# Graph aggregation and a gated expert layer on eight cores: three row groups share the stream of x, the expert products come last, and the expert biases are one product per group

**Profile.** How to read it: one execution, slowest core, us unless ns; L and a number is a source line. 1 busy time by engine, 2 the same in 40 slices (tenths; PEclk the granted TensorE clock), 3 DMA queues, 4 the chain that set the end, 5 groups by cost and what they waited for, 6 DMA issues and landing times.

```text
span 118.8 us, 2426 instructions; the slowest of 8 cores (116.8 to 118.8 us)
## 1 busy us (share of the span) xinstructions
PE 108.7 (92%) x777; PEld 97.1 (82%) x777; DVE 88.9 (75%) x160; ACT 60.4 (51%) x105; POOL 38.4 (32%) x73
## 2 busy tenths in 40 slices
PE   3996899992999989999999999999999999999980
PEld 1334799981999989899999899989898899887870
DVE  1437899997997557996796799699995572665892
ACT  4047998899993999765879303620530011101200
POOL 5175667888598208203060500004100200010000
PEclk9999999999999999999999999999999999999999
DMA  1999996939598999999700000000000002000101
GB/s 50 254 214 244 359 244 237 325 64 321 164 183 258 357 312 175 348 334 377 320 18 6 0 0 0 3 6 0 0 0 0 0 6 88 0 0 3 47 0 44
DMA packets 6061, 15.92 MB, mean 134 GB/s; under 512 B 1048, under 2 KB 1560, under 8 KB 6048
## 3 DMA queue, kind: packets, MB, share of 16 engines
q1 hardware_dynamic: 6048, 15.76, 44.1%
HBM read 15.23 MB, written 0.52 MB: 133 GB/s over the span
## 4 chain that ended last, share of the span: by engine, by line
PE 33%; DMA 21%; ACT 15%; issue 12%; DVE 9%; POOL 5%; SPq 2%; DVEq 0%; ACTq 0%; POOLq 0%
DMA adj_in<-adj_shared 14%; PE bank L939 13%; ACT x_in L482 7%; DMA adj_in<-adj_late 7%; PE bank L877 5%; PE bank L879 4%; PE bank L878 4%; ACT adj_hi L473 4%; PE bank L936 2%; DVE adj_lo L626 2%; ACT w_hi L501 2%; POOL rstd L416 1%; SPq L358 1%; PE bank L881 1%; PE bank L882 1%
## 5 line engine op out<-in xcount | busy, mean ns | idle before, releaser
L877 PE MATMUL bank<-xn_hi,adj_hi 128*128 128x258 f32 x128 | 37.1, 290 | 4.7 <-DVE xn_lo L612 4.6
L879 PE MATMUL bank<-xn_hi,adj_lo 128*128 128x258 f32 x128 | 36.1, 282 | 0.0
L878 PE MATMUL bank<-xn_lo,adj_hi 128*128 128x256 f32 x128 | 35.9, 281 | 0.0
L877 PEld LDWEIGHTS bank<-xn_hi,adj_hi 128*128 128x128 f32 x128 | 24.1, 189 | 6.5 <-issue 6.2
L881 PE MATMUL bank<-xn_hi,mask 128*128 128x258 f32 x96 | 27.1, 283 | 0.0
L882 PE MATMUL bank<-xn_lo,mask 128*128 128x256 f32 x96 | 27.0, 281 | 0.0
L473 ACT ACTIVATE adj_hi<-adj_in 128x1024 fp32r<-128x1024 f32 (+1 forms) x19 | 17.4, 917 | 14.9 <-DMA adj_in<-adj_shared 7.2
L878 PEld LDWEIGHTS bank<-xn_lo,adj_hi 128*128 128x128 f32 x128 | 24.2, 189 | 0.3
L879 PEld LDWEIGHTS bank<-xn_hi,adj_lo 128*128 128x128 f32 x128 | 24.2, 189 | 0.0
L626 DVE TENSOR_TENSOR adj_lo<-adj_in,adj_hi 128x1024 fp32r<-128x1024 f32 (+1 forms) x19 | 21.1, 1108 | 2.2 <-ACT adj_hi L473 2.1
L882 PEld LDWEIGHTS bank<-xn_lo,mask 128*128 128x128 f32 x96 | 18.1, 189 | 0.0
(11 more groups left out here) (85 smaller groups left out, 134.4 us busy)
## 6 DMA issues: line engine op xcount, KB each, us to landing
adj_in<-adj_late SPq DMA_DIRECT2D x8, 512.0 KB, 11.5
x_in<-x_all SPq DMA_DIRECT2D x5, 512.0 KB, 5.1
adj_in<-adj_shared SPq DMA_DIRECT2D x5, 512.0 KB, 6.9
x_in<-w_exp SPq DMA_DIRECT2D x4, 512.0 KB, 13.3
x_in<-x_all SPq DMA_DIRECT2D x6, 256.0 KB, 7.1
adj_in<-adj_shared SPq DMA_DIRECT2D x6, 256.0 KB, 7.7
x<-x_own SPq DMA_DIRECT2D x1, 512.0 KB, 11.2
out<-x SPq DMA_DIRECT2D x4, 128.0 KB, 2.0
```

What stands on the lines that cost most here:

```text
L877: nc.tensor.matmul(agg[g][:, 0:DX], a_hi, x_hi, start=start, stop=False)
L878: nc.tensor.matmul(agg[g][:, 0:D], a_hi, x_lo, start=False, stop=False)
L879: mm = nc.tensor.matmul(agg[g][:, 0:DX], a_lo, x_hi, start=False, stop=stop)
```

**Timings so far.**

| what | value |
|---|---|
| time, median of 3 runs (lowest to highest) | 120.07 us (119.89 to 120.7) |
| time of the profiled execution | 120.3 us |
| its span on the slowest core (all cores) | 118.8 us (116.8 to 118.8) |
| TensorE matmul busy | 108.7 us (92%) |
| VectorE busy | 88.9 us (75%) |
| ScalarE, GpSimd busy | 60.4 us (51%), 38.4 us (32%) |
| first product of a tile starts | 10.90 us |
| last expert combination on VectorE starts, two taking | 115.53 us, 1.07 us |
| bytes moved | 15.92 MB, mean 134 GB/s |

**Computes.**

```python
def _layernorm(x, axis=-1, eps=1e-05): return (x - mean) / sqrt(var + eps)

# x: 4096 x 256, adj: 4096 x 4096, all f32
def gnn(cur, adj):
    mask = adj > 0
    head = mask / max(sqrt(sum(mask * mask, -1)), 1e-12)
    inc = adj + head
    return (inc @ cur) / sum(inc, -1)

def ffn(x, W_gate, b_gate, W_thr, b_thr, W_exp, b_exp):   # D = 256, E = 8 experts
    gate_logits = softmax(x @ W_gate + b_gate)
    thresholds = sigmoid(x @ W_thr + b_thr) * 0.25
    adapted = gate_logits - thresholds
    weights = adapted * (adapted >= 0)
    weights = weights / sum(weights)          # 1 where the sum is 0
    ex_out = einsum('td,edf->etf', x, W_exp) + b_exp[:, None, :]
    return einsum('etf,te->tf', ex_out, weights)

x = x + gnn(layernorm(x), adj)
x = x + ffn(layernorm(x), W_gate, b_gate, W_thr, b_thr, W_exp, b_exp)
```

**Modification.** Three groups (0, 1, 2) instead of two now take part while x streams in, in 16 chunks of 2 blocks; only the joined group 3 follows on the normalised x. The drain of the three groups (counts, degrees, sums, second normalisation) is placed beside the joined group's tiles. The 16 expert steps come after all tiles, in one row, and use five banks in turn. The bias product of every expert step goes away: the gate weights of a group are turned by TensorE, split in two parts, and multiplied with the split biases in one product of 128x256 per group, which VectorE adds to the rows. The scaled mask product is added on VectorE straight from the banks, without the scaled copy on ScalarE; the second accumulator `odd_sums` is gone, so the two experts of a step are added to the same rows one behind the other.

```diff
-SHARED = 2
...
-BATCHES = ((0, 1), (2,), (3,))
...
+SHARED = 3
+JOINED = SHARED
+CHUNK = 2
+CHUNKS = J // CHUNK
...
+RING = 24
+ADJ_RING = 4
+X_RING = 8
...
+BATCHES = (tuple(range(SHARED)), (JOINED,))
...
+TILE_LOAD_AT = (1, 3, 5, 7)
+OTHERS_LOAD_AT = 6
+OWN_LOAD_AT = 10
+W_LOAD_AT = (13, 15)
...
+SPREAD_AT = 9
+SCALE_MASK_AT = (11, 11, 13, 14)
+JOIN_AT = (12, 12, 14, 15)
...
+TURN_AT = (24, 28)
+BIAS_AFTER = (1, 1, 1, 0)
...
-        weight_n = sb("weight_n", [P, G, E])
+        weight_n = sb("weight_n", [P, G, P])
+        weight_turned = xn_lo[:, 0:G * P // D, :].rearrange("p j d -> p (j d)").rearrange("p (g i) -> p g i", i=P)
...
-        agg = [bank[0], bank[2], bank[4], bank[0]]
+        agg = [bank[0], bank[2], bank[4], bank[6]]
...
+            def load_tile(i):
+                sp.dma_start(arrived(CHUNKS + i), adj_joined[:, i, :]).then_inc(adj_landed[CHUNKS + i], 16)
...
-            for k in range(X_CHUNKS):
-                if k + 1 < X_CHUNKS:
+            for k in range(CHUNKS):
+                if k + 1 < CHUNKS:
                     load_x(k + 1)
-                first, blocks, _ = STEPS[k]
-                load_adj(k, adj_shared[:, first * SHARED * P:(first + blocks) * SHARED * P])
-                if k == OTHERS_AFTER:
+                load_adj(k)
+                if k in TILE_LOAD_AT:
+                    load_tile(TILE_LOAD_AT.index(k))
+                if k in W_LOAD_AT:
+                    load_w(W_LOAD_AT.index(k))
+                if k == OTHERS_LOAD_AT:
...
+                if k == OWN_LOAD_AT:
+                    sp.dma_start(x1[:, :, :], x_own).then_inc(own_landed, 16)
+            for q in range(len(W_LOAD_AT), W_QUARTERS):
+                load_w(q)
...
+            def weight_high(b):
+                act.wait_ge(weight_turned_once, groups_of(b).stop)
+                first, n = BATCHES[b][0], len(BATCHES[b])
+                nc.scalar.activation(weight_turned[:, groups_of(b), :],
+                                     bank[6][:, first * P:(first + n) * P].rearrange("p (g i) -> p g i", g=n), ACT.Copy
+                                     ).then_inc(weight_hi_ready, 1)
...
+            w_high(0)
+            w_high(1)
+            high(CHUNKS)
+            w_high(2)
+            high(CHUNKS + 1)
+            w_high(3)
+            high(CHUNKS + 2)
+            high(CHUNKS + 3)
+            for g in BATCHES[0]:
+                turn_high(g)
+            exponents(0)
+            choose(0)
+            turn_high(JOINED)
+            weight_high(0)
+            exponents(1)
+            choose(1)
+            weight_high(1)
...
+            def scale_mask(i):
+                dve.wait_ge(spread_ready, 1)
+                if i >= 2:
+                    dve.wait_ge(joined, i - 1)
+                along = inv_spread.unsqueeze(1).to_broadcast([P, TILE_BLOCKS, P])
+                nc.vector.scalar_tensor_tensor(blocks(scaled(i)), blocks(arrived(CHUNKS + i)), 0.0, along, ALU.is_gt, ALU.mult
+                                               ).then_inc(mask_scaled_ready, 1)
+            def join(i):
+                dve.wait_ge(mask_scaled_ready, i + 1)
+                nc.vector.tensor_tensor(arrived(CHUNKS + i), arrived(CHUNKS + i), scaled(i), ALU.add).then_inc(joined, 1)
...
+            def bound_counts():
+                dve.wait_ge(step_done, CHUNKS)
+                for g in BATCHES[0]:
+                    nc.vector.tensor_scalar(count_least[:, g:g + 1], agg_m[g][:, D:D + 1], NORM_EPS ** 2, None, ALU.max
+                                            ).then_inc(bounded, 1)
+            def counts():
+                for g in BATCHES[0]:
+                    nc.vector.tensor_copy(count[:, g:g + 1], agg_m[g][:, D:D + 1]).then_inc(counted, 1)
+            def degrees():
+                dve.wait_ge(counted, SHARED)
+                dve.wait_ge(inverse_ready, 1)
+                for g in BATCHES[0]:
                     nc.vector.scalar_tensor_tensor(degree[:, g:g + 1], count[:, g:g + 1], inv_norm[:, g:g + 1],
                                                    agg[g][:, D:D + 1], ALU.mult, ALU.add).then_inc(degree_ready, 1)
...
+            def inverse_degrees():
+                dve.wait_ge(degree_ready, SHARED)
+                groups = groups_of(0)
                 nc.vector.reciprocal(inv_degree[:, groups], degree[:, groups]).then_inc(inv_degree_ready, 1)
-                dve.wait_ge(scaled_ready, groups.stop)
-                for i, g in enumerate(BATCHES[b]):
-                    nc.vector.tensor_tensor(agg_sum[:, i, :], agg[g][:, 0:D], agg_sum[:, i, :], ALU.add
-                                            ).then_inc(drained, 1)
...
+            def add_first(g):
+                if g == 0:
                     dve.wait_ge(own_landed, 16)
-                for i, g in enumerate(BATCHES[b]):
-                    aggregate = agg[g][:, 0:D] if g == JOINED else agg_sum[:, i, :]
-                    nc.vector.scalar_tensor_tensor(x1[:, g, :], aggregate, inv_degree[:, g:g + 1], x1[:, g, :],
...
+            def add_masked(g):
+                dve.wait_ge(masked_scale_ready, 1)
+                dve.wait_ge(added_first, g + 1)
+                nc.vector.scalar_tensor_tensor(x1[:, g, :], agg_m[g][:, 0:D], masked_scale[:, g:g + 1], x1[:, g, :],
+                                               ALU.mult, ALU.add).then_inc(added, 1)
...
+            def weight_low(b):
+                dve.wait_ge(weight_hi_ready, b + 1)
+                low_rows = slice(PART_ROWS[2], PART_ROWS[2] + E)
+                first, n = BATCHES[b][0], len(BATCHES[b])
+                part = weight_turned[low_rows, groups_of(b), :]
+                nc.vector.tensor_tensor(part, bank[6][low_rows, first * P:(first + n) * P].rearrange("p (g i) -> p g i", g=n),
+                                        part.bitcast(F32), ALU.subtract).then_inc(weight_lo_ready, 1)
+            def add_bias(g):
+                dve.wait_ge(bias_out_ready, SHARED if g < SHARED else G)
+                dve.wait_ge(combined, combined_by(EXPERTS.index((g, BIAS_AFTER[g]))))
+                nc.vector.tensor_tensor(x1[:, g, :], bias_out[g], x1[:, g, :], ALU.add).then_inc(bias_added, 1)
+            def combine(n):
+                g, q = EXPERTS[n]
+                dve.wait_ge(weights_ready, g + 1)
                 for i in range(PAIR):
-                    for at in range(2):
-                        g, q = EXPERTS[n + at]
-                        e = q * PAIR + i
-                        dve.wait_ge(combined, PAIR * n + at + 1 if i else PAIR * n)
-                        nc.vector.scalar_tensor_tensor(x1[:, g, :], bank[ffn_bank[n + at]][:, i * D:(i + 1) * D],
-                                                       weight_n[:, g, e:e + 1], x1[:, g, :], ALU.mult, ALU.add
-                                                       ).then_inc(combined, 1)
...
+            w_low(0)
+            w_low(1)
+            low(CHUNKS)
+            w_low(2)
+            low(CHUNKS + 1)
+            bound_counts()
+            counts()
+            w_low(3)
+            low(CHUNKS + 2)
+            degrees()
+            inverse_degrees()
+            add_first(0)
+            add_first(1)
+            add_masked(0)
+            add_first(2)
+            statistics(0)
+            add_masked(1)
+            variance(0)
+            low(CHUNKS + 3)
+            statistics(1)
+            add_masked(2)
+            variance(1)
+            statistics(2)
+            normalise(0)
+            variance(2)
+            normalise(1)
+            turn_low(0)
+            normalise(2)
+            turn_low(1)
+            turn_low(2)
+            inverse_degree_joined()
+            add_joined()
+            statistics(JOINED)
+            variance(JOINED)
+            top(0)
+            normalise(JOINED)
+            thresholds(0)
+            weights(0)
+            combine(0)
+            turn_low(JOINED)
+            combine(1)
+            weight_low(0)
+            combine(2)
+            combine(3)
+            top(1)
+            combine(4)
+            thresholds(1)
+            combine(5)
+            weights(1)
+            for g in BATCHES[0]:
+                add_bias(g)
+            for n in range(6, len(EXPERTS)):
+                combine(n)
+                if n == 8:
+                    weight_low(1)
+                if n == EXPERTS.index((JOINED, BIAS_AFTER[JOINED])):
+                    add_bias(JOINED)
...
+            def turn_weights(b):
+                pe.wait_ge(weights_ready, groups_of(b).stop)
+                if b == 0:
+                    pe.wait_ge(added, G)
+                else:
+                    pe.wait_ge(weight_lo_ready, b)
+                for g in BATCHES[b]:
+                    nc.tensor.transpose(weight_out[g], weight_n[:, g, :], ident[:, :]).then_inc(weight_turned_once, 1)
+            def biases(b):
+                pe.wait_ge(weight_lo_ready, b + 1)
+                pe.wait_ge(b_parts_ready, 1)
+                pe.wait_ge(logits_ready, 2)
```

(173 more changed lines are left out.)

668 lines of the change are left out of this document (230 added, 438 removed).

**Estimate beforehand.** The prediction took TensorE to bound the kernel where the change acts: tiles from 11.3, stream to 71.5, joined tiles to 86.3, experts and gates to 111, VectorE's lag to 114, store and offset 4: 118.0 us, range 115.3 to 121.5.

**Effect.** The edit cost 2.2% of the run time.

The kernel after takes 122.85 us (median of 4 runs, 122.29 to 123.64), the kernel before 120.16 us in the same comparison: a ratio of 1.022, 95% interval 1.014 to 1.030. It is slower by 2.7 us; 118.0 was predicted.

The account below looks back on a forecast made before the run.

Parts of the forecast that it names:

- TensorE's list: TensorE's products: 16 bias products, 3.7 us, go; four turnings and four narrow bias products, about 0.9 us, come back.
- The stream: Tiles while x comes in: bound by TensorE, waits shrink, 57 + 3 us for counts and gaps, ending at 71.5 us.
- The drain: Between stream and experts: joined tiles with waits last to 86.3 us; the turning of group 0 waits 2 to 3 us.
- The start: Ahead of the stream: TensorE's first tile was put at 11.3 us.
- The biases: Expert steps: 16 wide bias products at 0.23 us each, 3.7 us, come off TensorE.
- The expert stage: After the joined tiles: experts and gates take 25 us, to 111; VectorE's lag carries it to 114.
- the term of VectorE's row: Expert stage: 16 pairs of dependent combinations, about 1 us each, with bias sums, end 2 to 3 us behind TensorE.
- The rival that the prediction named: From chunk 9 VectorE falls behind, later stages start 4 us late: 122 us; slower by over 1% had chance 0.20.

**Why the prediction was wrong.**

**The main cause.** The kernel became 2.7 us slower (122.85 against 120.16) although TensorE's list got shorter. VectorE's work for three groups, which before lay beside tiles and expert products, now stands in one row behind VectorE's last chunk of x, where the stream ends (the tiles that run while x comes in), and ahead of the first expert product. TensorE waits there: from 25 us behind its first tile on, each of the eight cores stood 0.0 to 0.8 us in gaps between products before, and 4.5 to 5.5 us after, 2.5 of them (3.3 on one core) between the stream's end and the first expert product, in the drain. The drain takes 16.6 us on the median core, while TensorE's own part of it, 32 joined tiles of 0.36 us and the turning of three groups, is 12 us. With only the four low parts of the expert weights (4 x 1.2 us of VectorE) taken out of that row, and TensorE's products as many as before, the drain took 13.0 us and the kernel 118.8 us: 4.0 us less, and faster than the kernel before the change (0.988, interval 0.984 to 0.992). What lay behind it did not stretch. In the kernel before nobody waited for these four low parts, which ran at 52.7 to 67.6 us beside TensorE's tiles; leaving them out there too was not tried, and neither was spreading the drain between other tiles without leaving anything out.

**TensorE's list: right.** The change was said to take 2.8 us net off it. On the cores that kept the full clock from the first tile on, the time from there to the last expert product, less the waits, was 100.2 to 100.7 us before (cores 0, 3 and 5) and 97.7 to 97.9 after (cores 1 and 2). The 2.5 us came off the list and were waited away.

**The stream: right.** It was said to end near 71.5 us with TensorE in charge; its last product starts at 71.7 us on the median core. Three groups per chunk do end the waits inside the stream, 3.6 us on the slowest core before; one core of eight still had one, of 1.3 us.

**The drain: the mechanism was right, its size was not.** 2 to 3 us of waits were forecast, and 1.44 + 1.08 us came on the slowest core. The prediction's sum gave the drain 14.8 us; it took 17.2 there. This is the largest term that failed, and two things were not in it. After the gap the products of the joined tiles came every 0.21 us instead of 0.12, at half the granted clock, for about 3 us. Four of eight cores had that; it costs 1.6 us, the 17.2 us of their drain against 15.6 us on three cores that kept the clock. And GpSimd's power of three counts, one small instruction, lasted 3.03 us while VectorE ran two wide two-input instructions, and VectorE then waited 0.83 us for it; with VectorE idle beside it, in the kernel without the low parts, it took 0.85 us. The two would make up the 2.4 us; that the 0.83 us reach the end of the drain is argued from the order of VectorE's row, no run takes them out alone.

**The start: too small.** The first tile was put 0.4 us later; on the median core it is 0.7 us later (11.8 against 11.1), 1.4 between the two slowest cores. Five cores then ran the first tiles at half clock, behind gaps of 2.1 to 3.1 us; two of the cores of the kernel before did so too, and three others of it did near 30 us, behind a gap of 2.25 us. With idle TensorE products put into these gaps and those of the drain, which kept the clock at 1.00, the time was 121.72 us, 1.1 us less, which is not clear of the runs' spread. The half clock adds to the loss; it is not the loss.

**The biases: the gain was counted on TensorE alone.** The 16 wide bias products were worth 3.7 us of TensorE in the prediction's sum, 2.8 net of what replaces them. The kernel before without any bias product is 2.1 us faster; the kernel after without the new bias path is 3.3 us faster. So the new path costs about as much as the old one, or more: as a net loss that is 1.2 us, within the spread, against the 4.0 us of the low parts in the drain. It moved work from TensorE to VectorE: four sums of about 0.36 us and two low parts (0.56 and 0.29 us) on an engine that already had 32 combinations in a row.

**The expert stage: the term of VectorE's row was mis-sized.** The prediction's sum had 27.7 us from the first expert product to the end of the combinations: TensorE 25, VectorE 3 behind it. It is 29.1, on every core alike: TensorE, which waits 1.8 us in front of bias products, ends after 28.1 us and VectorE 1.1 behind it. The first combination starts after 7.4 us, when the weights are there (8 were forecast), but the row from there to the start of the last combination is 21.3 us. With the bias products placed later TensorE's products took 25.7 instead of 27.8 us, without waits, and the stage became only 0.8 us shorter; VectorE then had no gap over 0.15 us from its first combination to its last. So VectorE sets this stage.

**The account** of the slowest core: 0.6 us late at the stream's end, 2.4 in the drain, 1.4 in the expert stage, 4.4 in all; 118.0 + 4.4 is 122.4, and the profiled execution took 122.29 us. The rival that the prediction named, VectorE falling behind in the last chunks of the stream (122 us), gives the time but not the place: the stream ended as forecast.

**What to carry to other kernels.**

When a change takes work from the busiest engine, write down what the second engine does in each stage, in order, and look for the stretch in which all of it has to be done before the first can go on. Work that is hidden between another engine's products costs little there (nobody waited for the four low parts before), and has nearly its full price in a row at a seam between two stages (4.0 us for 4.8 us of work here). Small work that goes to an engine with a closed row of steps is paid in full: here four sums and two low parts, with the products that feed them, cost 3.3 us, and the sixteen wide products that they replaced 2.1 us, equal within the spread. Price both by leaving each out.

**What the runs showed of the hardware.**

GpSimd's power of 128x3 counts took 3.03 us beside VectorE's two-input instructions of 128x1024 (two, 1.22 us each) and 0.85 us when VectorE was idle beside it, on all eight cores each; the spans on GpSimd are rough, but VectorE's own wait of 0.83 us for it bears this out. The Trainium skill ("SBUF — State Buffer", section "Summary: rules for kernel authors") says that while VectorE reads two operands from SBUF and GpSimd reads there too, the second to issue is blocked until the first has finished. The trace agrees that GpSimd is held, and shows it held through both instructions, which follow each other without a gap: the 3.03 us end 0.7 us behind the second.

A gap of 2.5 us with one short tile in it (81.5 to 84.6 us on the slowest core) was followed by half the granted clock on four cores, and on the four others, with the same two waits (1.44 and 1.08 us), it was not. Idle products in the gap kept the clock at 1.00 on all eight.
